# Splitting a ReLU output into two parts on ScalarE and GpSimd in place of VectorE, in a two-layer cross-attention kernel

## The chip, the cores and the metric

One core of one Trainium2 chip runs the whole program. The metric is device time in microseconds: 444.95 us is the median of three runs of the kernel before (443.17 to 446.23).

## The reference

Eight batch elements of 256 queries and 77 context keys, width 256, pass through two cross-attention layers. Only the first has a feed-forward, and the change lies in it:

```python
x = layernorm(attention + query, g1, beta1)
ff = relu(x @ w_ff1 + b_ff1) @ w_ff2 + b_ff2        # 256 -> 1024 -> 256
return layernorm(ff + x, g2, beta2)                 # layer 0
...
out = einsum(p, v) @ W_O + residual                 # layer 1: attention with a mask, no feed-forward
return layernorm(out) * gamma + beta
```

All inputs and outputs are float32.

## The kernel before, in words

**Precision by two parts.** Most float32 products are made of three matmuls on operands split in two: a rounded part in the type float32r, and the small remainder that rounding left. `products` (L346 to L350) issues high x high, high x low, low x high into one accumulator. Every activation that goes into such a product therefore has to be written twice, once rounded and once as the difference.

**Staging.** The program is software-pipelined over batches. Pass number b of `body` does layer 0's attention of batch b, the feed-forward, layer-0 end and layer-1 attention of batch p = b - 1, and the end of layer 1 of batch t = b - 2. Pass 0 and pass 1 are written out, passes 2 to 6 are a hardware loop, pass 7 is written out, pass 8 has no batch b, and `last_tail` closes. Each engine has its own `body` with its own fixed order; the engines meet only at semaphores. `nth(batch, per, k)` is the count that a semaphore has after its event k of a batch, with `per` events in each.

**Attention units.** A pass has up to eight units: four of layer 0 (two query tiles by two halves of the heads), four of layer 1. In TensorE's stream `s_(n)` makes a unit's scores, `t_(n)` transposes the probabilities of a unit before it, and `v_(n)` multiplies them with the values. VectorE's `d_(n)` takes the maximum and the difference straight from PSUM (`shifted`), ScalarE's `e_(n)` makes the exponentials and `c_(n)` copies the transposed probabilities.

**The feed-forward.** The hidden layer has FC = 8 chunks of 128 rows by S = 256 columns, handled as four pairs g = 0 to 3. TensorE's `ff1` (L470) fills one PSUM bank for a pair: pairs 0 and 1 at the end of the pass before, pair 2 after `t_(0)`, pair 3 behind it. ScalarE's `hidden` (L1047) applies bias and ReLU, 256 columns at a time, and writes the full result to `h_t`, which lies in the buffer of `w2` (so a trace names it `w`). VectorE's `split_hidden` (L831) then waits for the pair and calls `split` (L725): a copy that rounds to `h_s[:, 0]` (L727), and the subtraction `h_t - h_s[:, 0]` into `h_s[:, 1]` (L729). VectorE's order in a pass is pair 0, `d_(0)`, pairs 1, 2 and 3, `d_(1)`. TensorE's order is `s_(0) t_(0) ff1(2) ff1(3) v_(0) s_(1) t_(1)`, then one wait for all of `h_split` (L565), the second product of query tile 0 (24 matmuls in `to_rows`, L441, named `ring<-w_s,h_s` in a trace), `v_(1) s_(2) t_(2)`, the second product of tile 1 (24 more), `v_(2) s_(3) t_(3)`, then layer 1's value projection `values_1(p, 0)`, which waits for `ctx_b_ready`, and the transposes of the normalised rows (`normed_to_columns`, L437).

**GpSimd's order in a pass.** `block_keys(1, p)`: four products into `k_bd` (L1179). The bias added to `x_n` (L1226). The remainder of the context, `ctx_s` (L1238, raises `ctx_b_ready`). The inverse deviation for layer 0's second normalisation (L1191, L1193), without which VectorE cannot make `xhat` (L828). Then `block_keys(0, b + 1)` (L1175), the inverse deviation of the first normalisation, `block_values_0` (L1186), the inverse deviation of layer 1, and three times a gain and a shift (L1199, L1201): `x2_res`, `x1_res` (both `x_res` in a trace) and the output `o_n`. SyncE's loads and stores are not touched; the store of `o_n` waits for its shift, and the next load of `ctx_t` for `ctx_b_ready`.

Of the kernel before, what the change touches and what calls it, by code (L numbers as in the profile page):

```python
# [28 lines left out]
F32 = mybir.dt.float32  # L29
# [3 lines left out]
ALU = mybir.AluOpType  # L33
ACT = mybir.ActivationFunctionType
# [28 lines left out]
def nth(batch, per, k=0):  # L63

    return batch * per + (k + 1)


def build(nc, d, out):
    ctx = ExitStack()
    with ctx:  # L70
# [274 lines left out]
        def _(pe):  # L345
# [87 lines left out]
            def turn_rows(src, bank):  # L433
# [4 lines left out]
                                            src[:, qt, c * P:(c + 1) * P], ident[:])  # L438
                return last

            def to_rows(lhs, w, chunks, bank, qt):  # L441

                for c in range(chunks):
                    last = products(bank[:, qt * E:(qt + 1) * E], lambda l: lhs[:, l, c, qt * P:(qt + 1) * P],
                                    lambda r: w[:, r, c, :], c == 0, c == chunks - 1)
                return last
# [54 lines left out]
            def body(i, b, p, t):  # L501
# [21 lines left out]
                if p is None and t is None:  # L523

                    s_(0)

                    pe.wait_ge(ld_wout, 32)
                    pe.wait_ge(wv_bd_ready, 1)
                    for c in range(EC):
                        last = pe.matmul(ring[1][:, c * E:(c + 1) * E], wv_bd[:], w_out[:, c, :], start=True, stop=True)  # L530
                    last.then_inc(wvout_mm, 1)
                    s_(1)
                    t_(1)

                    pe.wait_ge(ld_rows, 32)
                    pe.wait_ge(ld_w1, 16)
                    fold_shift(w1, beta1c, range(0, 1), ring[0])
                    s_(2)
                    v_(1)
                    t_(2)  # L540
                    s_(3)
                    v_(2)
                    t_(3)
                    fold_shift(w1, beta1c, range(1, 3), ring[0])
                    v_(3)
                else:

                    s_(0)
                    t_(0)
                    if p is not None:  # L550

                        pe.wait_ge(k_b_ready[1], nth(p, 1))
                        ff1(p, 2, ring[1])

                        pe.wait_ge(h_ready, nth(p, FC, 1))
                        ff1(p, 3, ring[2])
                    v_(0)

                    s_(1)
                    t_(1)  # L560
                    if p is not None:
                        if not later(p):
                            pe.wait_ge(w2_b_ready, 2)

                        pe.wait_ge(h_split, nth(p, FC, FC - 1))  # L565
                        to_rows(h_s, w2_s, FC, ring[0], 0).then_inc(ff2_mm, 1)
                    v_(1)

                    s_(2)
                    t_(2)  # L570
                    if p is not None:
                        to_rows(h_s, w2_s, FC, ring[1], 1).then_inc(ff2_mm, 1)
                    if t is not None:

                        attention_out(1, t, ring[2])
                    elif p is not None:

                        pe.wait_ge(ld_qo1w, 32)
                        fold_shift(wq1, beta2c, range(EC), ring[2])
                    v_(2)  # L580

                    s_(3)
                    t_(3)
# [120 lines left out]
        def _(dve):  # L704
# [6 lines left out]
            def flat(a):  # L711
                return a.rearrange("p c q -> p (c q)") if len(a.shape) == 3 else a.rearrange("p c n q -> p (c n q)")
# [9 lines left out]
                dve.wait_ge(a_ready, count)  # L722
                dve.tensor_tensor(flat(split[:, 1]), src, flat(split[:, 0]).bitcast(F32), ALU.subtract).then_inc(done, 1)

            def split(dst, src, done, count):  # L725

                dve.tensor_copy(dst[0], src).then_inc(done, 1)  # L727
                dve.wait_ge(done, count)
                dve.tensor_tensor(dst[1], src, dst[0].bitcast(F32), ALU.subtract).then_inc(done, 1)  # L729

            def low_scaled_weight(split, w, g, c, a_ready, done):

                dve.wait_ge(a_ready, c + 1)
# [94 lines left out]
                    dve.tensor_scalar(xhat[n][:, qt, :], ysum[n][:, qt, :], mean_var[n][:, qt, 0:1],  # L828
                                      rstd[n][:, qt:qt + 1], ALU.subtract, ALU.mult).then_inc(xhat_ready[n], 1)

            def split_hidden(b, g):  # L831
                dve.wait_ge(h_ready, nth(b, FC, 2 * g + 1))
                split([flat(h_s[:, n, 2 * g:2 * g + 2]) for n in range(2)], flat(h_t[:, 2 * g:2 * g + 2]),
                      h_split, nth(b, FC, 2 * g))

            def low_query(b, bank):

                dve.wait_ge(q_a_ready, nth(b, 1))
# [4 lines left out]
            def body(i, b, p, t):  # L843
# [6 lines left out]
                        shifted(*unit[s], seq[s])  # L850


                if p is not None:
                    split_hidden(p, 0)
                d_(0)
                if p is not None:
                    split_hidden(p, 1)
                    split_hidden(p, 2)

                if p is not None:  # L860
                    split_hidden(p, 3)
                d_(1)
                if not later(b):
                    low_part(w_vout_s, ring[1][:], wvout_a_ready, 1, wvout_b_ready)
# [138 lines left out]
        def _(act):  # L1003
# [43 lines left out]
            def hidden(b, g, bank):  # L1047
                act.wait_ge(h_mm, nth(b, FC // 2, g))
                for f in (2 * g, 2 * g + 1):
                    act.activation(h_t[:, f, :], bank[:, (f % 2) * S:(f % 2 + 1) * S], ACT.Relu,  # L1050
                                   bias=h_shift[:, f:f + 1]).then_inc(h_ready, 1)

            act.dma_start(x_t[:], d["x_t"][0:P]).then_inc(ld_xt, 16)
            act.dma_start(ident[:], d["ident"]).then_inc(ld_const, 16)
# [110 lines left out]
        def _(pool):  # L1165
# [18 lines left out]
            def block_values_0(b):  # L1184
                pool.wait_ge(ld_ctx_ab, 16 * b + 16)
                pool.tensor_tensor(v_bd[0][:, :, :, 0:2 * HD], ctx_ab[:].rearrange("p a (j c) -> p a j c", c=2 * HD),  # L1186
                                   v_mask[:, :, :, 0:2 * HD], ALU.mult).then_inc(v_bd_ready[0], 1)

            def inverse_deviation(n, b):
                pool.wait_ge(mv_ready[n], nth(b, QT, QT - 1))  # L1190
                pool.tensor_tensor(var_eps[n][:], mean_var[n][:, :, 1], eps[:], ALU.add).then_inc(rstd_ready[n], 1)  # L1191
                pool.wait_ge(rstd_ready[n], nth(b, 2, 0))
                pool.tensor_tensor(rstd[n][:], var_eps[n][:], neg_half[:], ALU.pow).then_inc(rstd_ready[n], 1)  # L1193
# [22 lines left out]
            def body(i, b, p, t):  # L1216

                if p is not None:

                    if later(p):  # L1220
                        pool.wait_ge(scores_mm[1], nth(p - 1, UNITS * BANKS, UNITS * BANKS - 1))
                    block_keys(1, p)
                if b is not None:

                    pool.wait_ge(ld_xn, 16 * b + 16)
                    pool.tensor_tensor(x_n[:], x_n[:], b_out_r.unsqueeze(1).to_broadcast((P, QT, E)), ALU.add)\  # L1226
                        .then_inc(xres_ready, 1)
                if not later(b):

                    for n in range(2):  # L1230
                        chunks = slice(n * FC // 2, (n + 1) * FC // 2)
                        pool.wait_ge(w2_a_ready, n + 1)
                        pool.tensor_tensor(w2_s[:, 1, chunks], w2[:, chunks], w2_s[:, 0, chunks].bitcast(F32), ALU.subtract)\
                            .then_inc(w2_b_ready, 1)
                if p is not None:

                    pool.wait_ge(ctx_a_ready, nth(p, 1))
                    pool.tensor_tensor(ctx_s[:, 1], ctx_t[1][:], ctx_s[:, 0].bitcast(F32), ALU.subtract).then_inc(ctx_b_ready, 1)  # L1238

                if p is not None:  # L1240
                    inverse_deviation(1, p)

                if more(b):

                    pool.wait_ge(scores_mm[0], nth(b, UNITS * BANKS, UNITS * BANKS - 1))
                    block_keys(0, b + 1)

                if b is not None:
                    inverse_deviation(0, b)
                if more(b):  # L1250

                    pool.wait_ge(pv_mm[0], nth(b, UNITS, UNITS - 1))
                    block_values_0(b + 1)
                if t is not None:
                    inverse_deviation(2, t)
                if p is not None:

                    if later(p):
                        pool.wait_ge(y_ready[2], nth(p - 1, 1))
                    gain_and_shift(1, p, x2_res, g2_r, beta2_r, x2_res_ready)  # L1260
                if b is not None:

                    if p is not None:
                        pool.wait_ge(y_ready[1], nth(p, QT, QT - 1))
                    gain_and_shift(0, b, x1_res, g1_r, beta1_ff2_r[:], x1_res_ready)
                if not later(b):
                    pool.wait_ge(wo1_a_ready, 1)
                    pool.tensor_tensor(wo1_s[:, 1], wo1[:], wo1_s[:, 0].bitcast(F32), ALU.subtract).then_inc(wo1_b_ready, 1)
                    pool.wait_ge(wv1_a_ready, 1)
                    pool.tensor_tensor(wv1_s[:, 1], wv1[:], wv1_s[:, 0].bitcast(F32), ALU.subtract).then_inc(wv1_b_ready, 1)  # L1270
                if t is not None:
                    if later(t):
                        pool.wait_ge(stored, 16 * t)
                    gain_and_shift(2, t, o_n, gamma_r, beta_r, o_ready)
# [84 lines left out]
```

## Time and profile before

| what | value |
|---|---|
| profiled execution's span | 444.9 us |
| median of three runs | 444.95 us (443.17 to 446.23) |
| TensorE busy (matmul) | 375.0 us, 84% |
| VectorE busy | 338.2 us, 76% |
| GpSimd busy | 206.6 us, 46% |
| ScalarE busy | 172.1 us, 39% |
| mean granted TensorE clock | 0.914 |

The span is the time from the first to the last instruction of one profiled execution; it lies 0.05 us under the median of the runs, so sums may be made against either. Busy shares are means over the whole span. The granted clock is a share of full speed: 1.00 stands for 2.4 GHz, 0.50 for 1.2 GHz.

### The profile page before, as it was taken

How to read it: one execution, taken by the hardware profiler on the slowest of the kernel's cores; microseconds unless marked ns; L12 is line 12 of the kernel's file. 1: busy time of each engine (PE TensorE's matmuls, PEld its weight loads, DVE VectorE, ACT ScalarE, POOL GpSimd, SP SyncE). 2: the span in 40 equal slices, each digit the busy share in tenths (PEclk: the TensorE clock that was granted, in tenths of full speed). 3: DMA queues.
4: the chain of work that ended last, by engine and by line, in shares of the span. 5: the costliest groups of instructions: out<-in, count | busy, mean ns of one | idle time of the engine just before them, and what ended most of it. 6: DMA issues, size and time to landing. Idle time of an engine off the chain costs nothing.

```text
span 444.9 us, 8168 instructions
## 1 busy us (share of the span) xinstructions
PE 375.0 (84%) x2862; PEld 359.3 (81%) x2862; DVE 338.2 (76%) x684; ACT 172.1 (39%) x347; POOL 206.6 (46%) x193
## 2 busy tenths in 40 slices
PE   2967889899999499968999499976999499948784
PEld 2867789799999499958999499976999499947773
DVE  4785657876799867996689948997689956994474
ACT  2552424444545225441535315441535324430240
POOL 2366811681159603692068612693067710392051
PEclk9985889999999799996999889997999799997895
DMA  8913010301000410041000310022000110000001
GB/s 258 396 38 122 1 31 1 112 12 33 1 0 1 145 31 0 0 141 34 0 0 0 145 31 0 0 83 92 0 0 1 47 33 1 1 24 1 0 2 47
DMA packets 11459, 20.78 MB, mean 47 GB/s; under 512 B 2704, under 2 KB 4272, under 8 KB 11056
## 3 DMA queue, kind: packets, MB, share of 16 engines
q1 hardware_dynamic: 11152, 19.94, 13.3%
q10 hardware_dynamic: 288, 0.59, 0.4%
q8 instruction: 12, 0.20, 0.2%
q14 instruction: 7, 0.06, 0.0%
HBM read 18.43 MB, written 2.10 MB: 46 GB/s over the span
## 4 chain that ended last, share of the span: by engine, by line
PE 64%; DVE 20%; issue 7%; DMA 3%; ACT 2%; SPq 2%; POOL 1%; DVEq 0%; POOLq 0%; ACTq 0%
PE ring L349 27%; PE p_v L402 10%; DVE h_s L727 8%; PE p_s L349 6%; DVE h_s L729 6%; PE p_t L389 4%; PE p_v L405 4%; PE ring L437 3%; PE p_s L371 3%; DMA x_t<-in_x_t 3%; PE p_s L375 2%; PE ring L421 2%; DVE diff L786 1%; ACT w L1050 1%; PE ring L417 1%
## 5 line engine op out<-in xcount | busy, mean ns | idle before, releaser
L349 PE MATMUL ring<-w_s,h_s 128*128 128x256 f32 x384 | 62.4, 332 | 40.3 <-DVE h_s L729 40.3
L349 PEld LDWEIGHTS ring<-w_s,h_s 128*128 128x128 f32 x384 | 59.3, 240 | 42.2 <-DVE h_s L729 39.6
L1019 ACT ACTIVATE prob_t<-p_t 128x640 f32<-128x640 f32 x64 | 45.2, 706 | 80.5 <-PE p_t L390 79.9
L1009 ACT ACTIVATE prob<-diff 128x512 f32<-128x512 f32 x64 | 40.9, 638 | 83.4 <-DVE diff L786 83.2
L1175 POOL TENSOR_TENSOR k_bd<-k_s,side_mask 128x616 fp32r<-128x616 f32 x30 | 37.0, 1256 | 64.4 <-ACT k_s L1025 50.8
L402 PE MATMUL p_v<-v_bd,prob_t 128*128 128x34 f32 x512 | 65.2, 273 | 1.8 <-ACT prob_t L1019 1.8
L402 PEld LDWEIGHTS p_v<-v_bd,prob_t 128*128 128x128 f32 x512 | 63.8, 195 | 3.3 <-ACT prob_t L1019 2.6
L779 DVE TENSOR_REDUCE neg_max<-p_s 128x4 f32<-128x308 f32 x128 | 57.5, 472 | 9.1 <-PE p_s L375 5.1
L1191 POOL TENSOR_TENSOR var_eps<-mean_var,eps 128x2 f32<-128x2 f32 x23 | 4.5, 197 | 117.1 <-DVE mean_var L813 58.6
L786 DVE TENSOR_TENSOR diff<-p_s,neg_max 128x308 f32<-128x308 f32 x128 | 54.6, 467 | 0.1
L349 PE MATMUL ring<-xn_s,w_s 128*128 128x256 f32 x384 | 49.7, 286 | 0.0
L349 PEld LDWEIGHTS ring<-xn_s,w_s 128*128 128x128 f32 x384 | 47.0, 193 | 0.1
L729 DVE TENSOR_TENSOR h_s<-w,h_s 128x512 fp32r<-128x512 f32 x32 | 46.2, 1443 | 1.1
L1179 POOL TENSOR_TENSOR k_bd<-k_s,head_mask 128x616 fp32r<-128x616 f32 x32 | 46.5, 1480 | 0.0
L371 PE MATMUL p_s<-m_bias,ident_b 128*128 128x308 bf16 x128 | 39.6, 309 | 5.8 <-DVE k_bd L740 2.7
L727 DVE CAST h_s<-w 128x512 fp32r<-128x512 f32 x32 | 37.5, 1170 | 6.3 <-ACT w L1050 5.7
L349 PE MATMUL p_s<-k_bd,q_s 128*128 128x308 f32 x192 | 40.5, 339 | 0.0
L389 PE MATMUL p_t<-ident,prob 128*128 128x128 f32 x256 | 38.6, 273 | 0.2 <-ACT prob L1011 0.2
L818 DVE TENSOR_TENSOR ysum<-ring,x_res 128x256 f32<-128x256 f32 x16 | 6.8, 424 | 38.7 <-PE ring L349 38.7
L375 PE MATMUL p_s<-k_bd,x_s 128*128 128x308 f32 x128 | 32.8, 368 | 0.0
L389 PEld LDWEIGHTS p_t<-ident,prob 128*128 128x128 f32 x256 | 31.1, 141 | 0.6 <-ACT prob L1011 0.4
L405 PE MATMUL p_v<-v_bd,prob_t 128*128 128x136 f32 x128 | 30.9, 324 | 0.0
(103 smaller groups left out, 686.2 us busy)
## 6 DMA issues: line engine op xcount, KB each, us to landing
ctx_t<-in_ctx_t SPq DMA_DIRECT2D x16, 256.0 KB, 3.5
x_t<-in_x_t SPq DMA_DIRECT2D x7, 512.0 KB, 4.0
ctx_ab<-in_ctx_ab SPq DMA_DIRECT2D x8, 256.0 KB, 3.9
w<-in_w SPq DMA_DIRECT2D x2, 1024.0 KB, 10.1
x_n<-in_x_n SPq DMA_DIRECT2D x8, 256.0 KB, 2.7
out<-o_n SPq DMA_DIRECT2D x7, 256.0 KB, 2.0
rows<-in_rows SPq DMA_DIRECT2D x1, 1024.0 KB, 10.0
m_i<-in_mask SPq DMA_DIRECT2D x8, 77.0 KB, 2.3
```

Of the source, the lines that this page charges most:

```text
L349: last = pe.matmul(o, lhs(l), rhs(r), start=start and n == 0, stop=stop and n == 2)
L371: pe.matmul(o, ident_b[:], bias, start=True, stop=False)
L375: last = pe.matmul(o, x_s[:, n, half, tile], k_bd[0][:, r, half, heads, :], start=False, stop=(r == 1))
L389: pe.transpose(p_t[:, 0, j * P:(j + 1) * P], prob[:, j * P:(j + 1) * P], ident[:])
L402: pe.matmul(pv_all[:, half * PAIRS + j, :], prob_t[:, j * P:(j + 1) * P], v_bd[layer][:, 0, half * PAIRS + j, :], start=(half == 0 and j = ...
L405: pe.matmul(pv_all[:, half * PAIRS:(half + 1) * PAIRS, :], prob_t[:, PAIRS * P:], v_bd[layer][:, 1, half * PAIRS:(half + 1) * PAIRS, :], s ...
L727: dve.tensor_copy(dst[0], src).then_inc(done, 1)
L729: dve.tensor_tensor(dst[1], src, dst[0].bitcast(F32), ALU.subtract).then_inc(done, 1)
L779: dve.tensor_reduce(neg_max[:, n * BH:(n + 1) * BH], four[:, n], AX_X, ALU.max, negate=True)\
L786: dve.tensor_tensor(diff[:, n * BH:(n + 1) * BH], four[:, n], neg_max[:, n * BH:(n + 1) * BH].unsqueeze(2).to_broadcast((P, BH, KEYS)), AL ...
L1019: act.activation(prob_t[:], pt_flat, ACT.Copy).then_inc(prob_t_ready[layer], 1)
L1179: last = pool.tensor_tensor(k_bd[1][:, n, c], k_s[1][:, n, c].bitcast(F32).unsqueeze(1).to_broadcast((P, HH, KEYS)), head_mask[:].unsqueez ...
```

## The change

ScalarE runs the ReLU twice on the same PSUM columns: first into the rounded half `h_s[:, 0]`, then into `h_t` at full precision; only the second raises `h_ready`. GpSimd subtracts the two (`low_hidden`), four times per pass, as the first thing in its pass, ahead of `block_keys(1, p)`. VectorE's `split` and `split_hidden` are gone, eight instructions per pass. The semaphore `h_split` now has one event per pair instead of two, and TensorE's single wait becomes a wait inside the first query tile's product: pairs 0 and 1 ahead of chunk 0, pair 2 ahead of chunk 4, pair 3 ahead of chunk 6.

```diff
+            def ff2_rows(b, bank, qt):
+                for c in range(FC):
+                    if qt == 0 and c % 2 == 0:
+                        pe.wait_ge(h_split, nth(b, FC // 2, max(c // 2, 1)))
+                    last = products(bank[:, qt * E:(qt + 1) * E], lambda l: h_s[:, l, c, qt * P:(qt + 1) * P],
+                                    lambda r: w2_s[:, r, c, :], c == 0, c == FC - 1)
+                last.then_inc(ff2_mm, 1)
...
-                        pe.wait_ge(h_split, nth(p, FC, FC - 1))
-                        to_rows(h_s, w2_s, FC, ring[0], 0).then_inc(ff2_mm, 1)
+                        ff2_rows(p, ring[0], 0)
...
-                        to_rows(h_s, w2_s, FC, ring[1], 1).then_inc(ff2_mm, 1)
+                        ff2_rows(p, ring[1], 1)
...
-            def split(dst, src, done, count):
-                dve.tensor_copy(dst[0], src).then_inc(done, 1)
-                dve.wait_ge(done, count)
-                dve.tensor_tensor(dst[1], src, dst[0].bitcast(F32), ALU.subtract).then_inc(done, 1)
-            def split_hidden(b, g):
-                dve.wait_ge(h_ready, nth(b, FC, 2 * g + 1))
-                split([flat(h_s[:, n, 2 * g:2 * g + 2]) for n in range(2)], flat(h_t[:, 2 * g:2 * g + 2]),
-                      h_split, nth(b, FC, 2 * g))
...
-                if p is not None:
-                    split_hidden(p, 0)
                 d_(0)
-                if p is not None:
-                    split_hidden(p, 1)
-                    split_hidden(p, 2)
-                if p is not None:
-                    split_hidden(p, 3)
                 d_(1)
...
-                    act.activation(h_t[:, f, :], bank[:, (f % 2) * S:(f % 2 + 1) * S], ACT.Relu,
-                                   bias=h_shift[:, f:f + 1]).then_inc(h_ready, 1)
+                    z = bank[:, (f % 2) * S:(f % 2 + 1) * S]
+                    act.activation(h_s[:, 0, f, :], z, ACT.Relu, bias=h_shift[:, f:f + 1])
+                    act.activation(h_t[:, f, :], z, ACT.Relu, bias=h_shift[:, f:f + 1]).then_inc(h_ready, 1)
...
+            def low_hidden(b, g):
+                pool.wait_ge(h_ready, nth(b, FC, 2 * g + 1))
+                f = slice(2 * g, 2 * g + 2)
+                pool.tensor_tensor(h_s[:, 1, f], h_t[:, f], h_s[:, 0, f].bitcast(F32), ALU.subtract).then_inc(h_split, 1)
...
                 if p is not None:
+                    for g in range(FC // 2):
+                        low_hidden(p, g)
                     if later(p):
                         pool.wait_ge(scores_mm[1], nth(p - 1, UNITS * BANKS, UNITS * BANKS - 1))
                     block_keys(1, p)
```

## Rows read from the trace of the kernel before

**Rows 1.** The page, busy time of each engine.

```profile
PE 375.0 (84%) x2862; PEld 359.3 (81%) x2862; DVE 338.2 (76%) x684; ACT 172.1 (39%) x347; POOL 206.6 (46%) x193
```

**Rows 2.** Waits: engine, line, waited for: us in total, times, longest us.

```profile
PE ring L349 <- DVE h_s L729: 40.3, 8, 7.0
```

**Rows 3.** Timeline of PE, tile 0's second product, passes 1 to 8 without pass 5: start, us.

```profile
57.13 4.60 PE L349 MATMUL ring<-w_s,h_s 128*128 128x256 f32 x24 [2.39 <-DVE h_s L729]
103.43 3.02 PE L349 MATMUL ring<-w_s,h_s 128*128 128x256 f32 x24 [0.64 <-DVE h_s L729]
151.59 5.28 PE L349 MATMUL ring<-w_s,h_s 128*128 128x256 f32 x24 [6.06 <-DVE h_s L729]
202.04 5.49 PE L349 MATMUL ring<-w_s,h_s 128*128 128x256 f32 x24 [6.07 <-DVE h_s L729]
...
303.79 4.35 PE L349 MATMUL ring<-w_s,h_s 128*128 128x256 f32 x24 [6.06 <-DVE h_s L729]
353.26 5.15 PE L349 MATMUL ring<-w_s,h_s 128*128 128x256 f32 x24 [6.05 <-DVE h_s L729]
401.77 7.54 PE L349 MATMUL ring<-w_s,h_s 128*128 128x256 f32 x48 [6.97 <-DVE h_s L729]
```

**Rows 4.** Busy time by stretch in pass 4; PEclk is the granted clock.

```profile
196.00:202.00 6.00, 0.00 (x0) 0.00 (x0) 5.93 (x5) 0.70 (x1) 5.44 (x4) 0.91 0.63 217
202.00:207.50 5.50, 5.46 (x26) 5.46 (x26) 2.27 (x7) 1.35 (x3) 1.28 (x1) 0.50 0.01 2
```

**Rows 5.** One line's instructions on DVE: ns min/median/max, first and last start.

```profile
L727 DVE CAST h_s<-w x32: 410/1332/1512, 48.4 to 398.7; 128x512 fp32r<-128x512 f32 x32
L729 DVE TENSOR_TENSOR h_s<-w,h_s x32: 691/1596/1668, 49.9 to 400.1; 128x512 fp32r<-128x512 f32 x32
```

**Rows 6.** Timeline of POOL, pass 2 and then pass 4.

```profile
92.50 4.95 POOL L1179 TENSOR_TENSOR k_bd<-k_s,head_mask 128x616 fp32r<-128x616 f32 x4
...
190.95 1.75 POOL L1199 TENSOR_TENSOR o_n<-xhat,rows 128x512 f32<-128x512 f32 x1
...
194.01 6.02 POOL L1179 TENSOR_TENSOR k_bd<-k_s,head_mask 128x616 fp32r<-128x616 f32 x4
200.00 1.44 POOL L1226 TENSOR_TENSOR x_n<-x_n,rows 128x512 f32<-128x512 f32 x1
...
214.30 0.20 POOL L1191 TENSOR_TENSOR var_eps<-mean_var,eps 128x2 f32<-128x2 f32 x1 [8.04 <-DVE mean_var L823]
```

**Rows 7.** One line's instructions on POOL: ns min/median/max.

```profile
L1238 POOL TENSOR_TENSOR ctx_s<-ctx_t,ctx_s x8: 1266/1277/1728, 60.0 to 401.1; 128x512 fp32r<-128x512 f32 x8
L1199 POOL TENSOR_TENSOR o_n<-xhat,rows x7: 1272/1741/1747, 140.5 to 431.2; 128x512 f32<-128x512 f32 x7
```

**Rows 8.** Timeline of ACT, pass 4.

```profile
193.12 0.64 ACT L1009 ACTIVATE prob<-diff 128x512 f32<-128x512 f32 x1 [1.57 <-DVE diff L786]
...
193.85 1.55 ACT L1050 ACTIVATE w<-ring,shift_cols 128x256 f32<-128x256 f32 x4
```

**Rows 9.** Timeline of PE in pass 4, what stands around the second product.

```profile
195.70 0.27 PE L390 MATMUL p_t<-ident,prob 128*128 128x128 f32 x1
...
215.74 0.96 PE L349 MATMUL ring<-wv_s,ctx_s 128*128 128x256 f32 x6
216.53 0.60 PE L437 MATMUL ring<-ident,xhat 128*128 128x128 f32 x4
```

**Rows 10.** Timeline of the last pass, POOL and then PE.

```profile
395.16 6.01 POOL L1179 TENSOR_TENSOR k_bd<-k_s,head_mask 128x616 fp32r<-128x616 f32 x4
...
412.45 1.11 PE L437 MATMUL ring<-ident,xhat 128*128 128x128 f32 x4 [1.66 <-DVE xhat L828]
```

**Rows 11.** Chain that ended last, layer 1's keys in passes 2 and 3.

```profile
91.02 0.85 PE ring L421 x8
133.86 0.85 PE ring L421 x8
184.31 0.85 PE ring L421 x8
```

## The prediction

> **What bounds the kernel now.** I read the engines' busy shares first [rows 1]: TensorE is busy 84% of the span, VectorE 76%, ScalarE 39%, GpSimd 46%. So the question is what stands in TensorE's remaining 70 us. The waits answer it [rows 2]: 40.3 us in eight waits, all ahead of tile 0's second product, released by VectorE's subtraction L729. No other engine's lateness costs TensorE comparable time. The eight places are then seen one by one [rows 3] (pass 5 is not shown; it repeats pass 4, 6.07 and 5.49 us): passes 3 to 7 idle 6.05 to 6.07 us each, pass 8 idles 6.97, pass 1 2.39 and pass 2 only 0.64. The reader should also see the durations: the same 24 matmuls take 3.02 us in pass 2 but 4.35 to 5.49 us where a 6 us idle stood before them. The stretches say why [rows 4]: the granted clock is 0.50, the 1.2 GHz level, in the 5.5 us after the idle. So each wait costs its idle and about 2 us more.
>
> Why is VectorE late? One rounding copy ranges from 0.41 to 1.51 us and one subtraction from 0.69 to 1.67 us at one shape [rows 5]. The slow ones run while GpSimd works: in pass 4 GpSimd is occupied with `o_n` and then `k_bd` from 190.95 to 200.0 and with `x_n` until 201.4 [rows 6]. In pass 2, where no `o_n` work precedes, `k_bd` ended at 97.45, and VectorE's split was in time but for 0.64 us. Pass 2 is thus a witness of what a prompt split gives: key product to key product it took 133.86 - 91.02 = 42.8 us, and pass 3 took 50.5 [rows 11].
>
> **The change, part by part.** I work on pass 4 and carry it over.
>
> VectorE loses 64 instructions, 83.7 us of busy time. In passes 3 to 8 this is the four pairs on the path; by itself it would free all of idle and cold clock: 5 x (6.06 - 0) = 30.3 us of idle in passes 3 to 7, and (5.28 + 5.49 + 5.49 + 4.35 + 5.15) - 5 x 3.02 = 10.7 us of slow matmuls, 41.0 together or 8.2 a pass [rows 3]. The terms below take off what the new owners cost.
>
> ScalarE: every 256 columns are now read twice. Four such ReLUs took 1.55 us [rows 8], 0.39 each, so 64 more are 25 us busy on an engine that is 39% busy. On the path: pairs 2 and 3 began at 193.85 because `e_(0)` had waited 1.57 us for `d_(0)`, which sat behind VectorE's split of pair 0 [rows 8]. With that split gone the 1.57 us go, and the second ReLUs of pair 1 put back some 0.4 that its idle time did not hold (my choice between 0 and 0.8): `e_(0)` comes 1.2 us earlier, and pairs 2 and 3 take 3.1 us from 192.7 to about 195.8. TensorE reaches the product when its transposes end, at 195.97 [rows 9]. ScalarE's cost is therefore nothing on the path as long as GpSimd starts pair 3 after 195.8, which it does, next. If that cover were gone, the doubled ReLU would cost the 1.55 us per pass.
>
> GpSimd: four subtractions of 128x512, two SBUF inputs, float32r out. Nothing of this kind on hidden data exists; the nearest row is `ctx_s`, the same operation and shape: minimum and median 1.27 and 1.28 us, at most 1.73 while VectorE is busy in SBUF [rows 7]. I take 1.28, since VectorE's SBUF work is exactly what leaves this stretch; what VectorE then does there (`d_(0)`, `d_(1)`) reads PSUM. The Trainium skill, GPSIMD Engine Reference, section 4.1 Engine selection, speaks against this move: elementwise work with two inputs belongs on VectorE and runs about twice as slow on GpSimd. The trace agrees on undisturbed instructions, 0.69 against 1.27 us [rows 5, 7], and by that alone the four pairs would cost 5.1 us where VectorE's copy and subtraction at their minima cost 4 x 1.10 = 4.4; but they did not run at their minima.
>
> GpSimd is free for them at 194.0, when `k_bd` starts now [rows 6]. `o_n`'s product takes 1.74 us at the median and 1.27 at best [rows 7]; with the subtraction beside it gone I take 0.5 off: 193.5. Pairs ready at 194.8, 196.1, 197.3, 198.6. TensorE starts at 196.1, does four chunks in half of 2.83 us (a full tile without wait or slow clock), stands ready for chunk 4 at 197.5, for chunk 6 at 198.2, waits 0.4 for pair 3, and ends at 199.3 where it ended at 207.53: 8.2 us, or 7.9 with the mean cold clock of the five passes.
>
> Queued behind the subtractions on GpSimd: four `k_bd`, `x_n`, `ctx_s`, and the inverse deviation. Undisturbed they take 4.95 [rows 6], 1.28, 1.28 and 0.9 us, so `ctx_s` ends at 198.6 + 7.5 = 206.1. TensorE's `values_1` stood 8.2 us behind the product's end (215.74 - 207.53, [rows 9]) and would come at 207.5: covered by 1.4 us. The statistics stood at 214.30 [rows 6], so 206.1: GpSimd is free at the very moment that they come. Disturbed as before, the same chain is 194.0 + 4 x 1.33 + 6.02 + 1.44 + 1.28 = 208.1, inverse deviation at 209.0, `xhat` 0.75 later, and the transposes of row 216.53 at about 210.1: a saving of 6.4. I take 7.5 a pass, nearer the undisturbed end because pass 2's `k_bd` shows it without VectorE's load. `k_bd` itself is wanted only by the scores near 215, `x_n` later still, the next `ctx_t` load (issued off `ctx_s`) a whole pass later: no cost. `o_n`'s store stays where it is, its shift being ahead of the subtractions.
>
> Three semaphore waits more on TensorE and four events fewer: nothing that a row shows; bound 0 to 0.1 us a pass, inside the range.
>
> Sum: passes 3 to 7, 5 x 7.5 = 37.5. Pass 1: full relief would be 2.39 + 1.58 = 4.0; there GpSimd is idle early, ScalarE's doubled ReLU paces pair 3, so I take 3.9. Pass 2: 0.6. Pass 8: relief 6.97 + (7.54 - 5.66) = 8.9, but the chain of GpSimd holds: `k_bd` starts at 395.16 [rows 10], plus 5.1 for the subtractions, 4.95, 1.28, 0.9 and 0.75 gives 408.1 for the transposes that stood at 412.45: 4.4. Together 37.5 + 3.9 + 0.6 + 4.4 = 46.4. From the profiled 444.9 that is 398.5 us; the median of the runs is 0.05 us off, the same.
>
> **The rivals.**
> *GpSimd disturbed, not relieved.* The subtractions collide with ScalarE's and VectorE's traffic, 1.33 to 1.73 us each, and `k_bd` stays at 1.5. Saving 6.4 a pass at 1.33; at 1.73 another 1.6 less, 4.8. For it: every slow row of rows 5 and 7 lies in an overlap of the two engines. Against it: what overlaps is removed. Times: 444.9 - (5 x 6.4 + 8) = 405, down to 413.
> *The clock does not come back.* If waits of half a microsecond between the pairs were enough for the 1.2 GHz level, the 10.7 + 1.6 + 1.9 = 14 us of slow matmuls would stay: 412. Against it: pass 2's 0.64 us idle was followed by 3.02 us at full speed.
> *Full relief.* All 41.0 + 4.0 + 0.6 + 6 (pass 8) come: 393.
> *Slower.* GpSimd's chain becomes the bound by more than it frees. Place: from the first subtraction to the inverse deviation, 13.5 us undisturbed; it decides once it passes 13.5 + 7.5 = 21 us, a stretch of 1.56. VectorE's instructions were stretched 2.3 times (0.69 to 1.60, [rows 5]); GpSimd's at most 1.36 (1.27 to 1.73). At 2.3 the chain is 31 us and each of six passes loses 10: 444.9 + 60 = 505. The Trainium skill's GPSIMD Engine Reference, section 4.1, would set such a loss at a factor of two on the four subtractions. Only GpSimd's own rows price it here, and they stop at 1.36.
> *It does not do what it says.* VectorE's relief might be taken up by another late VectorE step; then TensorE would show in that place a wait on VectorE's maximum and difference (`d_(0)`, `d_(1)`). Against it: ScalarE, not TensorE, waited for them [rows 8], and VectorE's queue ahead of them only gets shorter. If all but a tenth to a third of the 46 us were lost so, the time would be 430 to 440; if all, 445.
>
> **How the numbers follow.** Forecast 0.66, disturbed 0.13, clock 0.05, full relief 0.10, slower 0.02, no effect 0.04 (half of it within 1%). A change of about 1% is what a measurement can tell from none. Faster by over 1%: 0.96; within: 0.02; slower: 0.02. The range runs from full relief, 392, to the milder part of the disturbed case, 409, and leaves out 2 in 10.
>
> **What would show it.** In the profile after: TensorE's wait ahead of the second product falls from 6.06 to at most 1 us a pass and names GpSimd's subtraction; its first 24 matmuls take 2.9 to 3.1 us; the granted clock in that stretch is 1.00; the subtractions' mean is 1.28 and `k_bd` L1179 falls from 1.48 to about 1.25; passes are 43 us. What would make it wrong: a new wait of TensorE at L437 or at `values_1` of over 1 us a pass, or subtractions of 1.5 us and more.

## The result: 395.6 us against 445.6, and the profile after

The changed kernel takes 395.61 us (median of four runs, 395.37 to 396.17); the kernel before took 445.59 us beside it (443.17 to 446.23). The ratio is 0.888, 95% interval 0.884 to 0.892. The forecast was 398.5 us in a range of 392 to 409. Two of the four executions of experiment 7 were in a slow state, over 1.5% above its fastest, so its time is the median of the other two.

The span of a profiled execution is some 1.8 us shorter than the time of the same execution (393.9 against 395.72 us here; the runs of the kernel before differ by as much, 444.7 against 446.6). So spans and times must not be mixed: the spans differ by 51.0 us, the medians by 50.0, and the forecast's gain of 46.4 us, which was taken off the span of 444.9, gives 399.2 us when it is taken off the median of 445.59.

The page of the changed kernel: its span, its busy row, which answers to [rows 1], and the chain that ended last, by engine:

```profile
span 393.9 us, 8225 instructions
PE 357.6 (91%) x2862; PEld 341.6 (87%) x2862; DVE 263.5 (67%) x620; ACT 193.0 (49%) x411; POOL 233.0 (59%) x225
...
PE 44%; POOL 26%; issue 16%; DVE 7%; ACT 3%; DMA 1%; POOLq 1%; DVEq 0%; SPq 0%; ACTq 0%
```

TensorE does the same 2862 matmuls in 17.4 us less busy time: that is most of the slow clock gone. VectorE lost 74.7 us, ScalarE gained 20.9, GpSimd 26.4. VectorE's 64 instructions were 83.7 us; some of the difference is a new stretch, that of the mask's conversion `m_bias`, which beside GpSimd's subtraction takes 1.24 us at 184.64 where it took 0.23 at 204.07 before. Nothing waits for it. GpSimd holds 26% of the chain that ended last, against 1% before: it now shares the path with TensorE.

The timeline of TensorE in a middle pass, what answers to [rows 3] and [rows 9] (the 24 matmuls of tile 0 stand in two rows, broken at the last pair; then `values_1` and the transposes):

```profile
183.09 0.27 PE L390 MATMUL p_t<-ident,prob 128*128 128x128 f32 x1
183.35 2.33 PE L349 MATMUL ring<-w_s,h_s 128*128 128x256 f32 x18
185.84 0.96 PE L349 MATMUL ring<-w_s,h_s 128*128 128x256 f32 x6 [0.17 <-POOL h_s L1183]
...
194.86 0.96 PE L349 MATMUL ring<-wv_s,ctx_s 128*128 128x256 f32 x6
195.66 0.60 PE L437 MATMUL ring<-ident,xhat 128*128 128x128 f32 x4
```

The 6.07 us idle before is now 0.17 us, ahead of the last pair. From the end of the transposes (183.36) to the end of the product (186.80) it is 3.4 us; before it was 11.6 (195.97 to 207.53). The clock in that stretch, against 0.91 and 0.50 in [rows 4] (in these rows the last three values are the granted clock, the DMA share and GB/s):

```profile
176.00:183.00 7.00, 7.00 (x61) 6.74 (x60) 2.26 (x6) 6.52 (x18) 6.84 (x6) 1.00 0.14 48
183.00:187.00 4.00, 3.83 (x32) 3.41 (x31) 3.01 (x7) 2.06 (x4) 4.00 (x5) 1.00 0.90 303
```

GpSimd's timeline in the same pass, what answers to [rows 6]:

```profile
178.17 1.30 POOL L1195 TENSOR_TENSOR o_n<-xhat,rows 128x512 f32<-128x512 f32 x1
179.54 1.29 POOL L1197 TENSOR_TENSOR o_n<-o_n,rows 128x512 f32<-128x512 f32 x1
180.80 4.99 POOL L1183 TENSOR_TENSOR h_s<-w,h_s 128x512 fp32r<-128x512 f32 x4
185.75 4.77 POOL L1170 TENSOR_TENSOR k_bd<-k_s,head_mask 128x616 fp32r<-128x616 f32 x4
190.47 1.29 POOL L1224 TENSOR_TENSOR x_n<-x_n,rows 128x512 f32<-128x512 f32 x1
191.72 1.27 POOL L1236 TENSOR_TENSOR ctx_s<-ctx_t,ctx_s 128x512 fp32r<-128x512 f32 x1
193.43 0.20 POOL L1187 TENSOR_TENSOR var_eps<-mean_var,eps 128x2 f32<-128x2 f32 x1 [0.44 <-DVE mean_var L826]
```

Every instruction has the length of an undisturbed one: `o_n` 1.30 instead of 1.75, four `k_bd` 4.77 instead of 6.02, `x_n` 1.29 instead of 1.44. The inverse deviation waited 0.44 us for VectorE, so GpSimd was in time. Pass 8 is the exception. TensorE waits there before the product, and again for `ctx_s` (1.91 us at 362.04):

```profile
353.50 2.31 PE L349 MATMUL ring<-w_s,h_s 128*128 128x256 f32 x18 [2.23 <-POOL h_s L1183]
```

The granted clock stays at 1.00 through both (350 to 366 us).

Where the 51.0 us came from, measured from one pass's key product (L421) to the next in the two timelines:

| stretch | before | after | gained | forecast |
|---|---|---|---|---|
| up to pass 1 | 42.9 | 43.2 | -0.4 | 0 |
| pass 1 | 48.0 | 43.6 | 4.4 | 3.9 |
| pass 2 | 42.8 | 41.9 | 0.9 | 0.6 |
| passes 3 to 7 | 251.5 | 212.8 | 38.7 | 37.5 |
| pass 8 and the end | 59.7 | 52.3 | 7.4 | 4.4 |

### The profile page after: what moved, and what is told of

Read it like the earlier page. It is cut to its first block, busy times and chain, and to the rows that moved or that the text cites. A ratio compares the mean times of both kernels' runs of the same rounds, so it can differ in the third digit from the quotient of the medians.

```text
span 393.9 us, 8225 instructions
## 1 busy us (share of the span) xinstructions
PE 357.6 (91%) x2862; PEld 341.6 (87%) x2862; DVE 263.5 (67%) x620; ACT 193.0 (49%) x411; POOL 233.0 (59%) x225
## 4 chain that ended last, share of the span: by engine, by line
PE 44%; POOL 26%; issue 16%; DVE 7%; ACT 3%; DMA 1%; POOLq 1%; DVEq 0%; SPq 0%; ACTq 0%
PE ring L349 17%; PE p_v L402 7%; POOL k_bd L1166 6%; POOL h_s L1183 6%; PE p_t L389 4%; POOL x_res L1195 4%; PE p_s L375 3%; PE p_v L405 3%; PE ring L437 2%; POOL x_res L1197 2%; PE p_s L371 2%; POOL o_n L1195 2%; PE p_s L349 2%; POOL rstd L1189 2%; POOL v_bd L1177 2%
## 5 line engine op out<-in xcount | busy, mean ns | idle before, releaser
L782 DVE TENSOR_REDUCE neg_max<-p_s 128x4 f32<-128x308 f32 x128 | 58.4, 475 | 45.3 <-PE p_s L375 41.3
L402 PE MATMUL p_v<-v_bd,prob_t 128*128 128x34 f32 x512 | 64.1, 270 | 1.8 <-ACT prob_t L1009 1.8
L402 PEld LDWEIGHTS p_v<-v_bd,prob_t 128*128 128x128 f32 x512 | 62.5, 191 | 3.3 <-ACT prob_t L1009 2.6
L349 PE MATMUL ring<-w_s,h_s 128*128 128x256 f32 x384 | 50.2, 284 | 3.6 <-POOL h_s L1183 3.4
L349 PEld LDWEIGHTS ring<-w_s,h_s 128*128 128x128 f32 x384 | 46.1, 188 | 6.4 <-POOL h_s L1183 6.4
L349 PE MATMUL ring<-xn_s,w_s 128*128 128x256 f32 x384 | 50.3, 287 | 0.0
L1183 POOL TENSOR_TENSOR h_s<-w,h_s 128x512 fp32r<-128x512 f32 x32 | 40.2, 1279 | 9.6 <-ACT w L1042 9.6
L1170 POOL TENSOR_TENSOR k_bd<-k_s,head_mask 128x616 fp32r<-128x616 f32 x32 | 38.1, 1224 | 0.0
L1041 ACT ACTIVATE h_s<-ring,shift_cols 128x256 fp32r<-128x256 f32 x64 | 31.2, 488 | 5.0 <-PE ring L349 5.0
L1042 ACT ACTIVATE w<-ring,shift_cols 128x256 f32<-128x256 f32 x64 | 31.6, 494 | 0.0
```

The costliest lines, as they stand in the source:

```text
L349: last = pe.matmul(o, lhs(l), rhs(r), start=start and n == 0, stop=stop and n == 2)
L402: pe.matmul(pv_all[:, half * PAIRS + j, :], prob_t[:, j * P:(j + 1) * P], v_bd[layer][:, 0, half * PAIRS + j, :], start=(half == 0 and j = ...
L782: dve.tensor_reduce(neg_max[:, n * BH:(n + 1) * BH], four[:, n], AX_X, ALU.max, negate=True)\
L1183: pool.tensor_tensor(h_s[:, 1, f], h_t[:, f], h_s[:, 0, f].bitcast(F32), ALU.subtract).then_inc(h_split, 1)
```

## The experiments

The trace agrees with the sum, but the change did four things at once: it took work from VectorE, gave some to ScalarE and some to GpSimd, and made TensorE's wait finer. My theory was that VectorE's split was late because GpSimd's work beside it stretched it. The rivals: VectorE had too much to do; the finer wait was what paid; GpSimd's hands were needed. The ratio given with each experiment is to the kernel before, run beside it on the same chip.

**Experiment 1, one wait.** The changed kernel with TensorE's single wait back:

```diff
-                    if qt == 0 and c % 2 == 0:
-                        pe.wait_ge(h_split, nth(b, FC // 2, max(c // 2, 1)))
+                    if qt == 0 and c == 0:
+                        pe.wait_ge(h_split, nth(b, FC // 2, FC // 2 - 1))
```

> The changed kernel, but TensorE waits once for all four pairs again, as before the change; the move to ScalarE and GpSimd stays. Theory (the time went with VectorE's late split; the finer wait only hides GpSimd's last subtractions): pair 3 is ready at 185.8 of the changed kernel's pass, TensorE stands at 183.36, so the product starts 2.4 us late and ends at 188.7 instead of 186.8: 1.9 us a pass, 7 passes, 13 us: 408 us, clock staying at 1.00. Rival (a 2.4 us idle already brings the 1.2 GHz level): another 2.2 us a pass, 424 us. Rival (the pass is bound by GpSimd's later chain, not by this wait): under 400 us.

Measured: 415.03 us, ratio to before 0.934 (0.929 to 0.940). So the finer wait is worth 19.4 us (415.03 less 395.61) once the work is moved, 6 more than I expected. A middle pass and pass 8 in TensorE's timeline of that run show why:

```profile
192.04 3.02 PE L349 MATMUL ring<-w_s,h_s 128*128 128x256 f32 x24 [2.55 <-POOL h_s L1182]
...
370.23 8.16 PE L349 MATMUL ring<-w_s,h_s 128*128 128x256 f32 x48 [4.76 <-POOL h_s L1182]
```

In passes 3 to 7 it is as the theory had it: 2.5 us idle, the clock stays up (3.02 us for 24 matmuls), a pass is 44.65 us instead of 42.64. But pass 1 (2.32 us idle, 4.25 us for the 24) and pass 8 (4.76 us idle, 8.16 us for 48 against 5.9 at full speed) drew the slow clock: it is at 0.50 from 58.0 to 61.0 us in pass 1, and from about 368.6, inside the wait, to 375 in pass 8. The clock rival was wrong for the loop and right for the two ends.

**Experiment 2, pair waits alone.** The kernel before, only the wait made finer, with VectorE's counts:

```diff
-                        pe.wait_ge(h_split, nth(p, FC, FC - 1))
-                        to_rows(h_s, w2_s, FC, ring[0], 0).then_inc(ff2_mm, 1)
+                        ff2_rows(p, ring[0], 0)     # waits nth(b, FC, 2 * max(c // 2, 1) + 1) ahead of each pair
```

> The kernel before, with TensorE's one wait replaced by the three waits by pair; VectorE still makes both halves. Theory: pairs 1, 2 and 3 are ready at 196.0, 199.0 and 202.0 of pass 4, so TensorE does half the product in the idle time and ends at about 202.8 instead of 207.5: 4 to 4.7 us a pass in passes 3 to 7, 3 to 4 in passes 1 and 8: 415 us. If the broken stretches still bring the slow clock: 425 us. Rival (the finer wait is worth nothing without the move): 440 to 445 us.

Measured: 439.88 us, 0.989 (0.984 to 0.994). This was a clear miss: 5 us where I expected 30, or 20 with the slow clock. TensorE's timeline of a middle pass, and under it the busy time by stretch behind the product:

```profile
192.50 1.65 PE L349 MATMUL ring<-w_s,h_s 128*128 128x256 f32 x12
195.49 0.97 PE L349 MATMUL ring<-w_s,h_s 128*128 128x256 f32 x6 [1.33 <-DVE h_s L737]
198.53 1.65 PE L349 MATMUL ring<-w_s,h_s 128*128 128x256 f32 x6 [2.06 <-DVE h_s L737]
```

```profile
198.50:206.00 7.50, 6.95 (x29) 6.38 (x30) 4.90 (x14) 1.44 (x4) 1.26 (x1) 0.50 0.17 45
206.00:209.70 3.70, 3.70 (x25) 3.70 (x24) 0.08 (x1) 0.60 (x1) 0.00 (x0) 0.68 0.00 0
```

The product did start early and the idle shrank from 6.07 to 3.4 us in two pieces. But the granted clock fell all the same, and stayed down longer. A mean of 0.68 over the second stretch is 0.50 until 208.4 and 1.00 from then on, so it was at 0.50 for about 10 us, from 198.1; before, by [rows 4] and the stretch behind them, it was for 6.8, from 200.9 to 207.7. Pass to pass it is 51.1 us (180.62 to 231.74), no shorter than before. How long the slow stretch lasts differs from pass to pass: tile 1's product took 4.26, 4.33, 2.99, 3.56 and 3.93 us in passes 3 to 7, and 3.08 at full speed. The whole 5 us came from passes 1, 2 and 8. TensorE's busy time rose to 382.7 us.

**Experiment 3, GpSimd holds.** The kernel before, one wait more, no work moved:

```diff
                         pool.wait_ge(scores_mm[1], nth(p - 1, UNITS * BANKS, UNITS * BANKS - 1))
+                    pool.wait_ge(h_split, nth(p, FC, FC - 1))
                     block_keys(1, p)
```

> The kernel before, with one wait more: GpSimd starts the four k_bd products of a pass only when VectorE has split all four pairs. No work is moved. Theory (the split is late because GpSimd's work beside it stretches VectorE's instructions from 0.41 and 0.69 to 1.4 and 1.6 us): pairs 2 and 3 take 1.1 us each, the product starts at about 197.3 instead of 202.0 with the clock near 1.00: 403 us, L727 and L729 with means near 0.6 and 0.9. Rival (VectorE simply has too much to do there): L727 and L729 stay at 1.2 and 1.4 us, and GpSimd's chain is 5 us later: 445 to 470 us.

Measured: 401.99 us, 0.904 (0.898 to 0.909). One wait brought 42.5 of the 50 us. VectorE's two lines (ns min/median/max), against [rows 5], and then the timelines of GpSimd and of VectorE in one pass show it happen:

```profile
L727 DVE CAST h_s<-w x32: 414/427/1516, 47.4 to 359.1; 128x512 fp32r<-128x512 f32 x32
L729 DVE TENSOR_TENSOR h_s<-w,h_s x32: 691/693/1672, 47.9 to 359.6; 128x512 fp32r<-128x512 f32 x32
```

```profile
179.98 1.34 POOL L1201 TENSOR_TENSOR x_res<-x_res,beta_ff_r 128x512 f32<-128x512 f32 x1
181.28 1.75 POOL L1199 TENSOR_TENSOR o_n<-xhat,rows 128x512 f32<-128x512 f32 x1
183.11 1.29 POOL L1201 TENSOR_TENSOR o_n<-o_n,rows 128x512 f32<-128x512 f32 x1
187.62 4.77 POOL L1179 TENSOR_TENSOR k_bd<-k_s,head_mask 128x616 fp32r<-128x616 f32 x4 [3.21 <-DVE h_s L729]
```

```profile
180.22 1.65 DVE L729 TENSOR_TENSOR h_s<-w,h_s 128x512 fp32r<-128x512 f32 x1
...
183.34 1.35 DVE L727 CAST h_s<-w 128x512 fp32r<-128x512 f32 x1
184.72 0.69 DVE L729 TENSOR_TENSOR h_s<-w,h_s 128x512 fp32r<-128x512 f32 x1
185.33 0.42 DVE L727 CAST h_s<-w 128x512 fp32r<-128x512 f32 x1
185.78 0.69 DVE L729 TENSOR_TENSOR h_s<-w,h_s 128x512 fp32r<-128x512 f32 x1
```

The medians fall from 1.33 and 1.60 to 0.43 and 0.69 us. While GpSimd's `o_n` runs, until 184.4, VectorE's copy takes 1.35 us; the next, beside an idle GpSimd, takes 0.42. The Trainium skill, GPSIMD Engine Reference, section 1 Specifications, says that the two engines share their SBUF interfaces and that VectorE's instructions contend when they run in a two-port mode or have two SBUF inputs; the trace agrees: the copy and the two-input subtraction are stretched, the maximum over PSUM (L779) is not, 0.459 to 0.480 us in all 128 instances of the kernel before. That the copy, which has one SBUF input, runs in a two-port mode is not shown by a row.

**Experiment 4, VectorE subtracts.** The changed kernel, the subtraction back on VectorE in its old places; ScalarE still rounds:

```diff
+                if p is not None:
+                    low_hidden(p, 0)      # now dve.tensor_tensor(..., ALU.subtract)
                 d_(0)
+                if p is not None:
+                    low_hidden(p, 1)
+                    low_hidden(p, 2)
+                    low_hidden(p, 3)
                 d_(1)
```

> The changed kernel, but VectorE makes the subtraction again, in its old places in the order; only the rounding copy has gone to ScalarE, and GpSimd has no work of the split. Theory: one stretched instruction of 1.6 us a pair instead of two of 3.0; pair 3 is ready 0 to 0.5 us later than in the changed kernel: 395 to 399 us. Rival (GpSimd's hands are needed): TensorE waits 1 us and more a pass, 403 to 412 us.

Measured: 392.35 us, 0.885 (0.879 to 0.891). GpSimd's hands were not needed. VectorE's line, then TensorE's timeline, where a product has no wait inside or ahead:

```profile
L837 DVE TENSOR_TENSOR h_s<-w,h_s x32: 676/750/1550, 48.0 to 348.7; 128x512 fp32r<-128x512 f32 x32
```

```profile
182.07 3.07 PE L349 MATMUL ring<-w_s,h_s 128*128 128x256 f32 x24
```

The subtraction's median is 0.75 us, not the 1.6 I had allowed: VectorE now waits for ScalarE between the pairs (26.6 us in 25 waits). GpSimd is busy beside it all the same, and here it is mostly GpSimd's instructions that are stretched (the last section comes back to that). So the overlap need not be gone: with half of the split's instructions left on VectorE, TensorE waits for them only once, for 0.5 us. GpSimd's share of the chain that ended last is 5%, against 26% in the changed kernel.

**Experiment 5, both waits, no work moved.** The edits of experiments 2 and 3 together.

> The kernel before with both waits of the two experiments before it and no work moved: GpSimd holds its k_bd products until VectorE has split all pairs, and TensorE waits pair by pair. Theory (the cause is the overlap of two engines, and what is left after removing it is 1.2 us of idle that the finer wait hides): passes of 42.3 to 42.8 us, 392 to 397 us, level with the changed kernel. Rival (the finer wait is worth nothing or moves the slow clock, as it did alone): 400 to 405 us, as with the held GpSimd alone.

Measured: 394.35 us, 0.886 (0.880 to 0.892), level with the changed kernel. The finer wait, worth 5 us when VectorE was stretched, takes another 7.6 here. It hides the 1.2 us of idle of a pass, which makes a pass 0.6 us shorter (42.80 against 43.38) in passes 3 to 7; the rest came in passes 1, 2 and 8, where the idle of pass 8 fell from 3.13 to 0.90 us.

**Experiment 6, a filler.** The kernel before with TensorE kept busy in the wait:

```diff
+                        if later(p):
+                            pe.wait_ge(h_ready, nth(p, FC, 3))
+                            for _ in range(40):
+                                pe.matmul(ring[0][:, 0:S], w1_s[:, 0, 0, 0:P], xn_s[0][:, 0, 0, :], start=True, stop=True)
                         pe.wait_ge(h_split, nth(p, FC, FC - 1))
```

> The kernel before with 40 idle matmuls (128x256, results overwritten) put into TensorE's wait for the split, in passes 2 to 8; nothing else changes, VectorE's split is as late as before. It measures the clock's share of the loss by itself. Theory (the slow matmuls after the idle are 1.3 to 2.5 us a pass, 10.7 us in passes 3 to 7 and 1.9 in pass 8): the wait shrinks to about 1.3 us, the 24 matmuls behind it take 3.0 instead of 5.3 us; pass 2, which hardly waited, pays about 4.1 us: 436 us although 280 matmuls were added. Rival (the slow stretch after the idle costs nothing that the path feels): 449 us.

Measured: 437.80 us, 0.980 (0.975 to 0.985), with 280 useless matmuls in it. TensorE's timeline of a middle pass, and the busy time by stretch over the product:

```profile
196.12 4.96 PE L568 MATMUL ring<-xn_s,w_s 128*128 128x256 f32 x40
202.45 3.01 PE L349 MATMUL ring<-w_s,h_s 128*128 128x256 f32 x24 [1.37 <-DVE h_s L733]
```

```profile
202.00:207.50 5.50, 5.05 (x43) 4.94 (x44) 4.17 (x13) 1.35 (x3) 1.27 (x1) 1.00 0.00 0
```

VectorE is as late as before: the product starts 17.9 us behind the key product in both. Yet passes 3 to 7 take 240.5 us instead of 251.5, 48.1 a pass instead of 50.3. The clock's share of each wait is thus 2.2 us, shown by itself; it agrees with the 10.7 us of slow matmuls of the prediction, 2.1 a pass.

**Experiment 7, subtract twice.** The changed kernel, each of GpSimd's subtractions made a second time behind the first:

```diff
+                pool.tensor_tensor(h_s[:, 1, f], h_t[:, f], h_s[:, 0, f].bitcast(F32), ALU.subtract).then_inc(h_twice, 1)
+                pool.wait_ge(h_twice, nth(b, FC // 2, g))
                 pool.tensor_tensor(h_s[:, 1, f], h_t[:, f], h_s[:, 0, f].bitcast(F32), ALU.subtract).then_inc(h_split, 1)
```

> The changed kernel, with GpSimd making each of its four subtractions twice: its chain is 5.1 us longer a pass. Theory (GpSimd's chain is the bound behind the second product by less than 1 us of slack, so all of it lands on the path): 4.5 us a pass, about 30 us in seven passes, and some slow clock where TensorE waits in pieces of 1.8 us: 424 to 436 us. Rival (GpSimd has slack after the change, at 59% busy): under 405 us.

Measured: 448.4 us (447.01 and 449.88), beside 446.25 for the kernel before (442.59 to 447.52): all of the gain is gone, and 53 us against the changed kernel instead of the 30 expected. TensorE's timeline, the busy time by stretch behind it, and GpSimd's timeline at the inverse deviation:

```profile
198.81 1.75 PE L350 MATMUL ring<-w_s,h_s 128*128 128x256 f32 x12 [2.78 <-POOL h_s L1186]
201.39 1.65 PE L350 MATMUL ring<-w_s,h_s 128*128 128x256 f32 x6 [0.83 <-POOL h_s L1186]
203.96 1.65 PE L350 MATMUL ring<-w_s,h_s 128*128 128x256 f32 x6 [0.93 <-POOL h_s L1186]
```

```profile
203.00:208.50 5.50, 4.57 (x22) 4.29 (x21) 1.03 (x3) 0.00 (x0) 5.50 (x5) 0.50 0.00 0
```

```profile
214.52 0.20 POOL L1190 TENSOR_TENSOR var_eps<-mean_var,eps 128x2 f32<-128x2 f32 x1 [3.42 <-DVE mean_var L827]
```

The added 5.1 us fell on the product (4.5 us of waits in three pieces), and the slow clock cost 3.9 us on top: from the start of tile 0's product to that of tile 1's it is 11.25 us here (198.81 to 210.06), 9.5 without the two inner waits, where the changed kernel needs 5.56 (183.35 to 189.08, less 0.17). The later part of GpSimd's chain did not bind: the inverse deviation waited 3.42 us for VectorE. My expectation had the price of the wait right and left the clock nearly out.

**The three best on one chip:**

> The changed kernel itself, on the same chip as the two variants that came out level with it or better. 394 to 397 us.

> ScalarE makes both ReLUs, VectorE the subtraction, GpSimd none of it, TensorE waits pair by pair. In the profiles its passes were 42.1 us against the changed kernel's 42.6 and its last pass waited less: 3 us (0.8%) faster than the changed kernel if that is real, 390 to 394 us; within 1 us of it if the difference lay between the chips.

> No work moved, two waits changed. In the profiles its passes were 42.8 us, 0.2 more than the changed kernel's, its last pass shorter: within 2 us of the changed kernel, 392 to 397 us.

Measured: 395.11 us for the changed kernel (ratio to before 0.886, 0.884 to 0.888), 392.65 with VectorE subtracting (0.879, 0.876 to 0.882), 395.53 with the two waits alone (0.886, 0.883 to 0.889). The second beats the changed kernel by 2.5 us, 0.6%, and the intervals do not touch; the third is level with it.

## Why the prediction was right, and where its steps missed

**The bound and its owner.** Right. The idle ahead of tile 0's product and the slow clock behind it were what the change removed: 38.7 of the 51.0 us lie in passes 3 to 7, forecast 37.5, 7.7 a pass against 7.5. The total lies between the forecast and the rival of full relief: 395.6 is 2.9 us under the one and 2.6 above the other. In passes 3 to 7 the forecast is the nearer (full relief had 41.0); what brought the total down is pass 8.

**GpSimd's price.** Right. 1.28 us taken, 1.28 measured (40.2 us in 32 subtractions); `k_bd`'s mean 1.48 to 1.22. The disturbed case did not come. Pair 3 cost TensorE 0.17 us where I had 0.4. In pass 8 two waits came on top, 2.23 us ahead of the product and 1.91 at `values_1`, both above the 1 us that the prediction gave as its bounds for a pass.

**ScalarE's price.** Right in size: 0.36 us a ReLU from start to start (175.22, 175.59, 175.95 in its timeline), and off the path: ScalarE gained 20.9 us busy (25 forecast), while no wait of TensorE's second product names it.

**Pass 8.** Mis-sized: 4.4 forecast, 7.4 came. The bound by GpSimd's chain was right in kind: TensorE waits for `ctx_s` and then for `xhat`, and the transposes stand 22.1 us behind the pass's key product instead of 27.2, which is 5.1 gained. The other 2.3 lie behind them: the end of the kernel was run at a mean clock of 0.83 and 0.77 before (409 to 419 us, then to the end), at 1.00 and 0.91 after. I had costed the slow clock only in the product itself.

**What VectorE's relief does.** The sentence that what VectorE's 64 instructions leave "by itself would free all of idle and cold clock" puts the weight wrongly. Experiment 5 keeps all 64 and is level with the changed kernel. What made the split late was its overlap with GpSimd's `k_bd`. Ending the overlap is enough with all the work in place (experiment 5), and so is taking half of the instructions off VectorE with GpSimd still busy beside the rest (experiment 4). My reading of rows 5 and 6 named that cause; the sum then went by instructions removed, and that both give nearly the same number is luck of this kernel.

**The slower rival.** Its mechanism exists, its deciding point was wrong. I let GpSimd's chain grow by 7.5 us before the gain was gone; experiment 7 lengthened it by 5.1 and was no faster than the kernel before. The step that failed is the slack: it was taken as the gain of a pass, idle plus clock, as if a new wait would not bring the slow clock back with it. As to the rule that the prediction weighed (the Trainium skill, GPSIMD Engine Reference, section 4.1), that such work belongs on VectorE: in experiment 4 VectorE's subtraction has a median of 0.75 us against GpSimd's 1.28, and that kernel is the 0.6% faster one. Here measurement and rule agree.

**The clock rival.** It did not come in passes 1 to 7, where the waits left were of 0.2 us, and in pass 8 the clock stayed up through waits of 2.23 and 1.91 us. That was not far from otherwise: a wait of 2.32 us drew it in pass 1 of experiment 1, pieces of 1.33 and 2.06 us with matmuls between did in experiment 2, and in experiment 7 it fell at about 200.2 us, behind the one wait of 2.78.

## What to carry to other kernels

Before work is moved off a late engine, compare the minimum and the median of its instructions at one shape: a factor of two or three says that a neighbour stretches them, and one wait that holds the neighbour's unhurried work may bring what a redistribution brings (here 42.5 of 50 us, and all of it with a finer wait). That is shown for this kernel and its shapes alone. Count an idle of TensorE with the slow clock that follows it, also where the idle is only broken into pieces, and when a wait is added as much as when one is removed.

## What the runs showed of the hardware that I had not expected

Breaking a 6.07 us wait into 1.33 and 2.06 us with matmuls between did not keep the clock: it fell 17.5 us behind the key product instead of 16.8, and stayed at the 1.2 GHz level longer (about 10 against 6.8 us in pass 4), so that a pass was no shorter. A single wait of 2.55 us each pass, after a long busy stretch, left it at 1.00 in experiment 1, as did the 2.23 us in pass 8 of the changed kernel, while a wait of 2.32 us in pass 1 of experiment 1 did not. What decides can't be told from these runs; that a wait's length alone does not can.

The stretching looks like taking turns. In experiment 3 VectorE's subtraction began at 180.22 under a GpSimd instruction that ended at 181.32, and ended at 181.87; GpSimd's next began at 181.28 under that subtraction and took 1.75 us instead of 1.27; VectorE's copy began at 183.34 under an instruction that ended at 184.40, and ended at 184.69. Whoever starts second ends about one own length, or less, after the first has ended. Experiment 4 shows the reverse order; VectorE's timeline and GpSimd's:

```profile
175.78 0.69 DVE L837 TENSOR_TENSOR h_s<-w,h_s 128x512 fp32r<-128x512 f32 x1 [0.89 <-ACT w L1054]
...
177.93 1.48 DVE L837 TENSOR_TENSOR h_s<-w,h_s 128x512 fp32r<-128x512 f32 x1
...
180.36 0.73 DVE L837 TENSOR_TENSOR h_s<-w,h_s 128x512 fp32r<-128x512 f32 x1 [0.95 <-ACT w L1054]
```

```profile
175.89 1.72 POOL L1209 TENSOR_TENSOR x_res<-x_res,beta_ff_r 128x512 f32<-128x512 f32 x1
177.58 1.29 POOL L1207 TENSOR_TENSOR o_n<-xhat,rows 128x512 f32<-128x512 f32 x1
...
180.51 5.67 POOL L1182 TENSOR_TENSOR k_bd<-k_s,head_mask 128x616 fp32r<-128x616 f32 x4
```

At 175.78 and 180.36 VectorE was first and kept 0.69 and 0.73 us, while GpSimd's instruction behind it took 1.72, and its four products 5.67 instead of 4.77; at 177.93 GpSimd was first and VectorE took 1.48. That the engines take turns is a reading of these rows; no run was made for it alone. It would say why the kernel before was hit so hard: VectorE's eight instructions of pass 4 each ran beside a busy GpSimd, and each seems to have queued behind one of its instructions of 1.22 to 1.28 us.
